# Three chunks of a two-pass graph kernel multiplied whole in float32, their features split a block later

## The edit

In block 0 of the second pass, chunks 10, 11 and 12 become whole chunks. The feature conversions 10, 11 and 12 move from positions 6 to 8 of that block to positions 5 to 7 of block 1, and VectorE's part of each waits until the whole chunk has been multiplied, since it writes over the float32 features. TensorE waits for the load of the features itself.

```diff
+WHOLE_H2 = (10, 11, 12)
...
-        self.native = p == 1 and is_native(b, k)
+        self.native = is_native(b, k) if p == 1 else b == 0 and k in WHOLE_H2
...
+        self.whole = None
...
-LAST_WHOLE = {}
...
-        LAST_WHOLE[k] = whole[-1]
...
         conversions.append(Conversion(1, k, place, first.g))
+        conversions[-1].whole = whole[-1]
...
-    first = step_at(1, k + 1, k) if k < EARLY else step_at(2, 0, k)
+    first = step_at(1, k + 1, k) if k < EARLY else step_at(2, 1 if k in WHOLE_H2 else 0, k)
     conversions.append(Conversion(2, k, first.g - (4 if k < NB - 1 and k >= EARLY else 3), first.g))
+    if k in WHOLE_H2:
+        conversions[-1].whole = step_at(2, 0, k)
...
-                if c.p == 1 and c.k in LAST_WHOLE:
-                    dve.wait_ge(chunk_used, LAST_WHOLE[c.k].g + 1)
+                if c.whole:
+                    dve.wait_ge(chunk_used, c.whole.g + 1)
...
-                    if st.b == 0:
+                    if st.turn == 0:
                         pe.wait_ge(item_loaded[st.k], 16)
+                    if st.turn == NB:
+                        pe.wait_ge(h2_loaded[st.k - EARLY], 16)
```

## The program it belongs to

```python
h = relu(layernorm(x))                                  # x: 10000 x 128
x = x + relu(adj @ (item_feat @ Wi.T + bi) + h @ Wu.T + bu)
h = relu(layernorm(x))
d = adj.sum(axis=1) ** -0.5                             # adj: 10000 x 10000 float32
x = x + (d[:, None] * adj * d[None, :] @ h) @ W.T + b
```

## Where the time went without the edit

| stretch, us | TensorE busy | VectorE busy | ScalarE busy | granted TensorE clock | DMA share, GB/s |
|---|---|---|---|---|---|
| whole span | 99% | 93% | 53% | 0.998 | 314 GB/s |
| 1570 to 1585 | 15.00 | 10.96 | 9.37 | 1.00 | 1.02, 415 |
| 1585 to 1600 | 13.29 | 14.38 | 10.96 | 1.00 | 1.02, 418 |
| 1600 to 1615 | 12.99 | 14.32 | 10.32 | 0.89 | 0.95, 354 |
| 1615 to 1630 | 14.13 | 13.09 | 12.09 | 1.00 | 0.91, 336 |
| 1690 to 1730 | 40.00 | 34.51 | 27.14 | 1.00 | 1.00, 397 |

### One profiled run, no edit

How to read it: one execution, slowest core, us unless ns; L and a number is a source line. 1 busy time by engine, 2 the same in 40 slices (tenths; PEclk the granted TensorE clock), 3 DMA queues, 4 the chain that set the end, 5 groups by cost and what they waited for, 6 DMA issues and landing times.

```text
span 2273.8 us, 26252 instructions
## 1 busy us (share of the span) xinstructions
PE 2251.2 (99%) x9792; PEld 1752.9 (77%) x9792; DVE 2108.7 (93%) x1883; ACT 1204.4 (53%) x929; POOL 435.1 (19%) x348
## 2 busy tenths in 40 slices
PE   8999999999999999999999999999999999999999
PEld 5566667777777788788788788788788887888887
DVE  7999999999999999999999999998888888888888
ACT  3344443444454454354354354456766676666665
POOL 2323332223222222222222222221000000000000
PEclk9999999999999999999999999999999999999999
DMA  9888877777777677777677677668999999999998
GB/s 383 349 318 315 317 302 285 301 289 274 282 263 263 250 269 256 262 266 252 260 268 252 257 271 253 254 219 328 379 400 394 403 397 401 401 408 411 415 409 301
DMA packets 118206, 714.91 MB, mean 314 GB/s; under 512 B 13120, under 2 KB 14144, under 8 KB 38208
## 3 DMA queue, kind: packets, MB, share of 16 engines
q1 hardware_dynamic: 98928, 679.72, 78.7%
q10 hardware_dynamic: 19152, 33.53, 4.0%
HBM read 695.45 MB, written 17.74 MB: 314 GB/s over the span
## 4 chain that ended last, share of the span: by engine, by line
PE 92%; DVE 4%; DMA 2%; ACT 1%; issue 1%; SPq 0%; ACTq 0%; DVEq 0%
PE s_ps L683 20%; PE s_ps L674 20%; PE s_ps L676 20%; PE s_ps L666 12%; PE part_ps L676 6%; PE part_ps L674 6%; PE part_ps L683 6%; DVE a_lo L486 2%; ACT a_hi L319 1%; DVE acc L515 1%; DMA raw<-adj 1%; PE nat L726 1%; PE nat L706 1%; PE nat L704 1%; PE h_ps L696 1%
## 5 line engine op out<-in xcount | busy, mean ns | idle before, releaser
L319 ACT ACTIVATE a_hi<-raw 128x2048 fp32r<-128x2048 f32 (+1 forms) x569 | 1065.0, 1878 | 787.1 <-PE s_ps L676 335.3
L486 DVE TENSOR_TENSOR a_lo<-raw,a_hi 128x2048 fp32r<-128x2048 f32 (+2 forms) x569 | 1228.6, 2164 | 129.4 <-ACT a_hi L319 123.9
L674 PE MATMUL s_ps<-a_hi,feat 128*128 128x512 f32 (+1 forms) x2196 | 875.2, 400 | 8.0 <-ACT a_hi L319 6.6
L676 PE MATMUL s_ps<-a_hi,feat 128*128 128x512 f32 (+1 forms) x2196 | 843.5, 385 | 0.0
L298 POOL TENSOR_TENSOR acc_plane<-acc_plane,raw 128x512 f32<-128x512 f32 (+1 forms) x340 | 434.2, 1277 | 1129.7 <-DVE a_lo L486 1052.2
L515 DVE TENSOR_TENSOR acc<-acc,raw 128x1536 f32<-128x1536 f32 (+1 forms) x360 | 619.6, 1721 | 5.5 <-DVE acc L515 0.5
L683 PE MATMUL s_ps<-a_lo,feat 128*128 128x512 f32 (+1 forms) x2196 | 588.2, 388 | 8.7 <-DVE a_lo L486 8.0
L674 PEld LDWEIGHTS s_ps<-a_hi,feat 128*128 128x128 f32 x2196 | 413.4, 188 | 104.5 <-issue 19.9
L683 PEld LDWEIGHTS s_ps<-a_lo,feat 128*128 128x128 f32 x2196 | 401.7, 188 | 108.5 <-DVE a_lo L486 31.6
L676 PEld LDWEIGHTS s_ps<-a_hi,feat 128*128 128x128 f32 x2196 | 413.7, 188 | 92.7 <-issue 14.1
L666 PE MATMUL s_ps<-raw,feat_f 128*128 128x512 f32 (+1 forms) x688 | 304.1, 589 | 0.0
(11 more groups left out here) (67 smaller groups left out, 684.4 us busy)
## 6 DMA issues: line engine op xcount, KB each, us to landing
raw<-adj SPq DMA_DIRECT2D x624, 1024.0 KB, 6.8
raw<-adj_last SPq DMA_DIRECT2D x30, 544.0 KB, 4.6
x_and_d<-x1d ACTq DMA_DIRECT2D x20, 258.0 KB, 5.3
x_in<-x_and_d ACTq DMA_DIRECT2D x20, 258.0 KB, 10.2
feat_f<-items SPq DMA_DIRECT2D x20, 256.0 KB, 8.6
x_in<-xs ACTq DMA_DIRECT2D x20, 256.0 KB, 3.0
out<-res ACTq DMA_DIRECT2D x20, 256.0 KB, 7.9
part_of_second<-res ACTq DMA_DIRECT2D x18, 256.0 KB, 2.4
```

The lines of the kernel that those rows point to most:

```text
L319: nc.scalar.activation(a_hi[:, st.s % SPLIT, 0:st.width], raw[:, st.slot, 0:st.width], ACT.Copy).then_inc(a_hi_ready, 1)
L486: nc.vector.tensor_tensor(a_lo[:, st.s % SPLIT, 0:width], raw[:, st.slot, 0:width], a_hi[:, st.s % SPLIT, 0:width].bitcast(f32), ALU.subtr ...
L674: nc.tensor.matmul(out_, feat[lo][:, t], high[:, t * n:t * n + n], start=opens and t == 0, stop=False)
L676: last = nc.tensor.matmul(out_, feat[hi][:, t], high[:, t * n:t * n + n], start=False, stop=False)
```

## On the chip

The edit hardly moved the run time (-0.19%).

The changed kernel takes 2270.81 us (median of 19 runs, 2269.98 to 2271.98) against 2275.03 us for the kernel before (19 runs, 2274.05 to 2276.84). The ratio is 0.9981, with a 95% interval of 0.9974 to 0.9988: faster by 4.2 us. The profiled execution took 2271.0 us with a span of 2269.2 us.

What follows compares the result with a forecast made beforehand. From chunk 9 of the second pass's first block VectorE was taken as the limit, TensorE for the rest. Saving 4.2 us there, less 0.2 us of TensorE wait in the next block, gave 2270.8 us, range 2269.0 to 2272.9.

Steps and rivals of the forecast that it cites:

- The way to a slower kernel: Second block: VectorE falls behind, whole chunks hold buffers, loads come late; 7 us of TensorE waits give 2278 us; slower: 0.04.
- Block 0 was forecast at 4.2 us saved: Second pass, first block: chunk 9 ends near 1598.7, whole chunks at 1609.3, block at 1627.2 us instead of 1631.4.
- paced by loads: First block of the second pass, up to chunk 9: full DMA engines (415 and 418 GB/s) set the pace, unchanged.
- The price of a whole chunk: TensorE, first block: 3.54 us per whole chunk, 0.82 us more than a split one, 2.5 us for three.
- The term for block 1: Next block: three conversions come back, VectorE catches up within two or three chunks, TensorE waits 0.2 us.
- The rest of the pass only moves forward: Second pass after the moved conversions: bound by TensorE, so it only starts earlier, with no further gain or loss.
- The clock was named as a risk: First block, 1600 to 1615 us: if the granted clock still dips (0.89), the gain shrinks by some 1.5 us.

## Afterwards

### Why the prediction came out right, and which of its terms was off

**The main cause.** In the first block of the second pass VectorE was late. From chunk 8 on it had a split and a feature conversion per chunk and the output and norms of the first pass's last rows, and TensorE waited for it (1.71 and 2.01 us for low parts in the trace, 0.71 us for a rounding that had itself waited for the norms). Multiplying three chunks whole, as float32 straight from their buffers, takes 6.6 us of splits and 2.0 us of conversions off VectorE there, and costs TensorE 2.1 us. The block became 4.0 us shorter, 60.89 us against 64.89. With 7.5 us of subtractions put back on VectorE, and nothing else changed, the kernel took 2274.69 us against 2270.81 us: all of the gain was gone. With 6.6 us of ScalarE's share put back instead it took 2271.09 us. The way to a slower kernel that the forecast named, loads that come late since whole chunks hold their buffers until TensorE is done, did not show: TensorE had no wait from the whole chunks to the end of the block, and the DMA engines' share was 1.01 there, against 0.95 and 0.91 before.

**Block 0 was forecast at 4.2 us saved, and 4.0 us were measured.** Chunk 9 ended at 1598.83 where 1598.7 was forecast, and the block at 1627.05 where 1627.2 was. 3.5 us of the gain lie behind chunk 9. The other 0.5 us lies ahead of it, and is no larger than what this part varies by: without the same conversions it took 32.67 and 32.48 us in two traces, and 33.25 and 33.27 us in two others, where loads came later, against 33.20 us before.

**The forecast's words "paced by loads" up to chunk 9 did not hold for TensorE.** The DMA engines were full in both traces (share 1.02, 418 GB/s from 1585 to 1600 us), and ScalarE waited for loads. But TensorE had no wait from 1570 to 1593.8 us in either kernel. Its next one, 1.71 us before and 1.27 us after, was for the split of chunk 8, which VectorE began 2.6 us (after: 1.7 us) behind the end of the rounding, since it was still at the output work of the first pass. The sum did not suffer, as it was worked out from VectorE's instructions from chunk 8 on.

**The price of a whole chunk was set a little high.** The forecast took 3.54 us from the group's mean over the first pass, 0.82 us above a split chunk; measured were 3.43 us, 0.71 us above the 2.72 us of a split one. The mean counts an end that overlaps the next chunk: a lone whole chunk of the first pass lasts 3.60 us in the records of the kernel before (from 204.80 us), and the next chunk's products begin 3.44 us after its start. The Trainium skill, page "FP8 and Floating Point Precision", section "TensorE Precision Notes", says that a true float32 product takes 4 passes through the array. The trace agrees in its times: 16 passes over 512 columns in 3.43 us are 0.214 us each, while the 12 matmuls of a split chunk come 0.227 us apart. So whole costs 1.26 times split, and saves all of VectorE's work on the chunk.

**The term for block 1 was mis-sized.** The forecast gave 0.2 us for the three conversions that moved there, since VectorE would catch up within two or three chunks. TensorE lost 1.06 us in the changed kernel (53.06 us against 52.00 for the same stretch), and 0.57 and 0.55 us in the two kernels with work put back, whose block 1 has the same instructions. So the conversions cost some 0.6 us. The step left out the queues behind the output work. At this place VectorE writes the output of the block before, and the split of the next chunk stands behind it. ScalarE can issue the output's store only when VectorE has written it, and the rounding of the next chunk stands behind the store. Two conversions ahead of the output delay both. Counted from the output products, the output work starts after 7.79 us instead of 7.19 in all three kernels, and the rounding after 9.9 us instead of 9.29 in the two with work put back. In the changed kernel the rounding starts 10.38 us after them, since ScalarE's issue of a row load took 0.93 us there and not 0.44 or 0.45. In the chain of waits of the changed kernel:

```profile
1646.13 1.13 DVE res L615 x4
1647.28 0.34 ACTq L424
1647.67 0.93 ACTq L413
1648.72 1.93 ACT a_hi L322
1650.67 2.30 DVE a_lo L489
1653.01 1.20 PE s_ps L688 x4
```

With the three conversions set behind the whole chunks of block 0 instead, in time that VectorE has to spare since the change, and with the row load issued in 0.45 us, this loss was gone (52.00 us) and the kernel took 2269.72 us.

**"The rest of the pass only moves forward" held in kind, and the match of the time was luck.** By the two terms above the gain would be 2.9 us, or 3.4 us with a row load of the usual length, and not 4.2. In the single profiles, the part from the output products in block 2 to the last ones of the kernel took 574.4 us before and 572.9 us after, 1.5 us less, and between 572.4 and 573.0 us in each of the four other kernels, of which two were no faster than the kernel before. The difference comes from the profile before: in its blocks 3 and 7 ScalarE's issue of the row load took 1.13 and 1.76 us, and from the output products in these blocks to the next ones it took 47.24 and 37.00 us, against 46.5 and 35.6 to 35.7 us in the five other traces. These 2.0 us, less some small differences the other way, are the 1.5 us, and the change does not touch these places. Why an issue takes longer now and then, and in how many of the executions behind the medians, was not settled. So the time matched the forecast to 0.01 us with one term 0.4 us too small, 0.9 us in the changed kernel's own trace, and with 0.8 to 1.3 us of the measured gain that no term accounts for.

**The clock was named as a risk, at 1.5 us, and that risk did not occur.** After TensorE's waits of 1.71 and 2.01 us the granted clock of the kernel before fell to the lower of its two levels, 1.2 GHz, for about 4 us (matmuls of 0.63 instead of 0.39 us). In the changed kernel it stayed at 2.4 GHz. The Trainium skill, page "TensorE: Matmul & The Clock Gate", section "What's actually happening", says that activity is what releases the throttle, and the trace agrees in kind: TensorE was busy for 15.00 of 15 us where it had been for 12.99. But the dip had cost block 0 of the kernel before nothing that its trace shows: with the waits filled by idle matmuls the clock stayed up, and the block still took 64.84 us, since TensorE then met VectorE earlier and waited 0.87 us for it. That kernel's time, 2274.07 us against 2274.70, is not told from no change. What a dip would cost the changed kernel, where TensorE waits for nobody, no run shows.

### What to carry to other kernels

Where one engine is late only in a short stretch, look for a form of the same work that loads another engine more and this one less, and use it for just as many pieces as the stretch needs: here 2.1 us more on TensorE bought 8.6 us on VectorE. Put what is postponed into idle time that the change itself opens, and before placing it ahead of some work ask which queues wait for that work in order; 0.6 us of delay on VectorE ahead of the output cost TensorE nearly as much, 0.55 and 0.57 us. Compare a part of the kernel that the change does not touch in several traces before giving its difference to the change: one slow DMA issue here was as large as the term in question. A dip of the clock on an engine that waits for another one is a symptom, and mending the dip alone need not bring time.

### What the runs showed of the hardware

- In the profiled execution of the kernel before, the granted clock fell to half after two waits of 1.71 and 2.01 us that lay 10 us apart, with TensorE at work for most of the time between them. In the run with VectorE's work put back, waits of 1.85 us (at 1596.6) and 1.29 us (at 1613.9), with whole chunks between them, left it at 1.00; so did waits of 0.35 and 0.65 us with idle matmuls ahead of them.
- A DMA issue in ScalarE's queue does not have a fixed length. The one of the row load took 0.44 or 0.45 us in most blocks, but 1.13 and 1.76 us in two blocks of the kernel before and 0.93 us in one of the changed kernel. It stands ahead of the next rounding, and the stretches around it were longer for TensorE by 0.7, 1.3 and 0.5 us. The conversions do not set its length: two other kernels have them in the same place and took 0.45 and 0.44 us there.
